# Routing of tokens to experts: sums over tiles on TensorE, places compared column by column, one product moved to ScalarE

**Profiler page.** One profiled execution on the slowest core, in us unless ns is written; L12 is line 12 of the kernel. 1 busy time (PEld: TensorE's weight loads), 2 busy tenths in 40 slices (PEclk: granted clock), 3 DMA queues, 4 the chain that ended last, 5 costly groups with the idle time before them and its releaser, 6 DMA issues. The chain is left out here.

```text
span 2077.8 us, 35152 instructions
## 1 busy us (share of the span) xinstructions
PE 1883.8 (91%) x12240; PEld 1099.7 (53%) x12241; DVE 1300.3 (63%) x2293; ACT 1028.6 (50%) x2008; POOL 520.4 (25%) x871
## 2 busy tenths in 40 slices
PE   8799999788689999959999999987988999995996
PEld 4344446333579999934232222253453444475995
DVE  4588874686633333367888888555587888744113
ACT  3356665577212222243677777754643666641334
POOL 3201114342233333223000000223253111143551
PEclk9899999899689999989999999998998999997998
DMA  7634403510911111055311121055035344051224
GB/s 180 143 87 67 66 3 84 118 33 9 367 49 35 34 35 33 29 162 128 68 32 32 32 46 18 1 126 107 17 79 128 49 63 63 2 203 34 71 70 145
DMA packets 99099, 158.20 MB, mean 76 GB/s; under 512 B 31447, under 2 KB 79063, under 8 KB 93783
## 3 DMA queue, kind: packets, MB, share of 16 engines
q1 hardware_dynamic: 87122, 131.79, 27.5%
q0 software_dynamic: 7488, 20.46, 3.1%
q10 hardware_dynamic: 4352, 4.20, 0.6%
HBM read 110.67 MB, written 44.72 MB: 75 GB/s over the span
## 5 line engine op out<-in xcount | busy, mean ns | idle before, releaser
L1933 ACT ACTIVATE arena<-psum 128x512 f32<-128x512 f32 (+1 forms) x1120 | 577.5, 590 | 305.6 <-PE psum L1879 210.3
L1678 DVE TENSOR_REDUCE arena<-psum 128x1 f32<-128x1024 f32 (+7 forms) x384 | 431.4, 1160 | 86.9 <-PE psum L1636 50.5
L1879 PE MATMUL psum<-arena 99*128 99x512 bf16 (+7 forms) x1280 | 369.4, 353 | 4.4 <-ACT arena L1933 2.1
L1636 PE MATMUL psum<-arena 96*128 96x512 bf16 (+7 forms) x1280 | 351.3, 358 | 23.9 <-SPq L2678 10.1
L2400 PEld LDWEIGHTS psum<-arena 128*128 128x128 f32 x2340 | 277.2, 194 | 7.4 <-ACT arena L2447 3.4
L1897 PE MATMUL psum<-arena 128*32 128x512 f32 (+3 forms) x2560 | 279.8, 537 | 0.7 <-ACT arena L1933 0.7
L2400 PE MATMUL psum<-arena 128*128 128x128 f32 x2340 | 278.3, 277 | 2.0 <-ACT arena L2447 1.4
L2493 DVE COPY arena<-arena 128x1536 f32 (+1 forms) x117 | 97.1, 831 | 285.0 <-PE psum L2400 282.5
L1664 DVE CUSTOM_DVE_ANT_0 arena<-psum,arena 128x1024 bf16<-128x1024 f32 (+3 forms) x224 | 217.6, 1021 | 53.3 <-PE psum L1636 53.0
L1879 PEld LDWEIGHTS psum<-arena 99*128 99x128 bf16 (+1 forms) x1280 | 120.5, 99 | 212.3 <-ACT arena L1933 120.7
L1636 PEld LDWEIGHTS psum<-arena 96*128 96x128 bf16 (+1 forms) x1280 | 109.3, 100 | 192.7 <-DVE arena L1678 44.3
(11 more groups left out here) (214 smaller groups left out, 2330.2 us busy)
## 6 DMA issues: line engine op xcount, KB each, us to landing
arena<-k_parts SPq DMA_DIRECT2D x144, 128.0 KB
q_halves<-arena SPq DMA_DIRECT2D x80, 192.0 KB, 2.9
arena<-q_halves SPq DMA_DIRECT2D x40, 384.0 KB, 4.9
arena<-in_L_ffn_up SPq DMA_DIRECT2D x8, 1408.0 KB, 17.6
arena<-q_halves SPq DMA_DIRECT2D x40, 256.0 KB, 5.3
k_parts<-arena SPq DMA_DIRECT2D x48, 192.0 KB, 3.2
arena<-in_L_ffn_down SPq DMA_DIRECT2D x9, 1024.0 KB, 13.3
arena<-y_rows SPq DMA_DIRECT2D x32, 256.0 KB, 4.3
```

The source lines that it names most:

```text
L1636: last = nc.tensor.matmul(dst[:, base + lo:base + hi], q[0:rows, qh, h, qb % 4 * P:qb % 4 * P + P], k[0:rows, h, key0 + lo:key0 + hi], sta ...
L1678: nc.vector.tensor_reduce(dst, src, AX.X, ALU.max).then_inc(t("taken"), 1)
L1879: last = nc.tensor.matmul(b[:, at0:at0 + width], kk[0:rows, h, kb * P:kb * P + P], q[0:rows, qh, h, c0:c1], start=True, stop=diag is None)
L1933: nc.scalar.activation(probs[k % at.ahead][:, heads[0]:heads[-1] + 1, c0:c1], bank[st_bank[no % 3]][:, 0:len(heads) * width].rearrange("p ...
```

**Timings so far.**

| what | value |
|---|---|
| time, median of 3 runs | 2089.47 us (2083.3 to 2092.75) |
| span of the profiled execution | 2077.8 us |
| PE busy | 1883.8 us, 91% |
| DVE busy | 1300.3 us, 63% |
| ACT busy | 1028.6 us, 50% |
| POOL busy | 520.4 us, 25% |

**Computes.**

```python
def _moe(h, gate_w, w1, w2):              # layer 1; layer 0 chooses in the same way
    t = h.reshape(B * S, D)
    logits = t @ gate_w
    top_v, top_i = jax.lax.top_k(logits, TOP_K)
    gates = jax.nn.softmax(top_v, axis=-1)
    combine = jnp.zeros((T, N_EXP), t.dtype).at[jnp.arange(T)[:, None], top_i].add(gates)
    hid = jax.nn.silu(jnp.einsum('td,edh->teh', t, w1))
    ye = jnp.einsum('teh,ehd->ted', hid, w2)
    out = jnp.einsum('te,ted->td', combine, ye)
```

**Change tried.** The counts summed over the tiles and lanes now come from one reduction of the counts in PSUM. The counts of earlier tiles are added on TensorE: after the product with `lower`, 15 products with ones accumulate into the same PSUM region, each over all later tiles. The first tiles come from one product with a triangle `earlier` made by GpSimd, and one reduction. `at_pos` is made by 32 `tensor_scalar` operations, one for each column of `pos_f`, where four `tensor_tensor` operations made it, and TensorE is released every 4 columns where it was every 8. The `signed` copy with the lane's number is made by ScalarE.

```diff
--- before.py
+++ after.py
@@ -2140,12 +2140,15 @@
                 return scratch[:, n * NT * NX:n * NT * NX + NT * k].rearrange("p (t e) -> p t e", t=NT)
 
             lg, tmp, oh1, lg2, oh2, ex, pos = (tile_of(n) for n in range(7))
-            acc = scratch[:, 8 * 128:8 * 128 + (NT + 1) * NX].rearrange("p (t e) -> p t e", t=NT + 1)
-            acc2 = scratch[:, 17 * 128:17 * 128 + (NT + 1) * NX].rearrange("p (t e) -> p t e", t=NT + 1)
+            sums = scratch[:, 8 * 128:8 * 128 + NX]
+            earlier, before_it = (scratch[:, 17 * 128 + n * 64:17 * 128 + n * 64 + 64]
+                                  .rearrange("p (e f) -> p e f", e=NX) for n in range(2))
             small = scratch[:, 10 * 128:11 * 128]
             m1, m2, mr, e2, den, s1 = (small[:, n * NT:n * NT + NT] for n in range(6))
             few = scratch[:, 11 * 128:11 * 128 + 64]
             tiles_f, tiles_i, start, base = (few[:, n * 8:n * 8 + 8] for n in (0, 1, 2, 3))
+            oh_both = scratch[:, 2 * 128:6 * 128].rearrange("p (k n) -> p k n", k=2)[:, :, 0:NT * NX]\
+                .rearrange("p k (t e) -> p k t e", t=NT)
             tiles_i = tiles_i.bitcast(I32)
             ohb = scratch[:, 12 * 128:12 * 128 + 64].bitcast(BF16)
             cmp = scratch[:, 13 * 128:13 * 128 + NTILE * (NX - 1)].rearrange("p (n e) -> p n e", n=NTILE)
@@ -2160,7 +2163,7 @@
             both = buf(2 * NT * NX).rearrange("p (k t e) -> p k t e", k=2, t=NT)
             slot_f, tile_f, kt_f = (buf(2 * NT) for _ in range(3))
             slot_i, tile_i, kt_i = (buf(2 * NT).bitcast(I32) for _ in range(3))
-            pos_b = buf(NT).bitcast(BF16)
+            pos_f = small[:, 6 * NT:8 * NT]
             at_pos = buf(2 * NT * P // 2).bitcast(BF16).rearrange("p (n q) -> p n q", n=2 * NT)
             at_tile = buf(2 * NT * NTILE // 2).bitcast(BF16).rearrange("p (n i) -> p n i", n=2 * NT)
             signed = buf(2 * NT * NTILE).bitcast(BF16).rearrange("p (n k i) -> p n k i", n=2 * NT, k=2)
@@ -2198,47 +2201,34 @@
                     V.tensor_tensor(ex, lg, over_e(m1), ALU.subtract).then_inc(t("ex_in"), 1)
                 V.tensor_tensor(e2, m2, m1, ALU.subtract).then_inc(t("ex_in"), 1)
                 dve.wait_ge(t("rank_ps"), 1)
-                V.memset(acc[:, 0, :], 0.0).then_inc(t("zero"), 1)
-                then(V.tensor_copy(acc[:, 1:NT + 1, :].rearrange("p t e -> p (t e)"), bank[0][:, 0:P]))
-                src, dst = acc, acc2
-                d = 1
-                while d < NT:
-                    V.tensor_copy(dst[:, 0:d + 1, :], src[:, 0:d + 1, :]).then_inc(t("zero"), 1)
-                    then(V.tensor_tensor(dst[:, d + 1:NT + 1, :], src[:, d + 1:NT + 1, :], src[:, 1:NT + 1 - d, :],
-                                         ALU.add))
-                    dve.wait_ge(t("zero"), 1 + d.bit_length())
-                    src, dst, d = dst, src, 2 * d
-                sums = src
-                then(V.tensor_scalar(tiles_i, sums[:, NT, :], float(P - 1), None, ALU.add))
+                then(V.tensor_reduce(sums, bank[2][:, 0:P].rearrange("p (t e) -> p e t", t=NT), AX.X, ALU.add))
+                then(V.tensor_scalar(tiles_i, sums, float(P - 1), None, ALU.add))
                 then(V.tensor_scalar(tiles_i, tiles_i, 7, None, ALU.arith_shift_right))
                 then(V.tensor_copy(tiles_f, tiles_i))
-                then(V.memset(start[:, 0:1], 0.0))
-                for e in range(NX - 1):
-                    then(V.tensor_tensor(start[:, e + 1:e + 2], start[:, e:e + 1], tiles_f[:, e:e + 1], ALU.add))
+                dve.wait_ge(t("counts"), 1)
+                then(V.tensor_tensor(before_it, earlier, tiles_f.unsqueeze(1).to_broadcast([P, NX, NX]), ALU.mult))
+                then(V.tensor_reduce(start, before_it, AX.X, ALU.add))
                 then(V.tensor_scalar(base, start, float(P), None, ALU.mult))
-                then(V.tensor_tensor(pos.rearrange("p t e -> p (t e)"), bank[0][:, P:2 * P],
-                                     sums[:, 0:NT, :].rearrange("p t e -> p (t e)"), ALU.add))
-                then(V.tensor_tensor(pos, pos, base.unsqueeze(1).to_broadcast([P, NT, NX]), ALU.add))
-                for k, oh in enumerate((oh1, oh2)):
-                    V.tensor_tensor(both[:, k], pos, oh, ALU.mult).then_inc(t("both"), 1)
-                dve.wait_ge(t("both"), 2)
+                dve.wait_ge(t("rank_ps"), 2)
+                then(V.tensor_tensor(pos, bank[0][:, 0:P].rearrange("p (t e) -> p t e", t=NT),
+                                     base.unsqueeze(1).to_broadcast([P, NT, NX]), ALU.add))
+                then(V.tensor_tensor(both, pos.unsqueeze(1).to_broadcast([P, 2, NT, NX]), oh_both, ALU.mult))
                 then(V.tensor_reduce(slot_f, both.rearrange("p k t e -> p (k t) e"), AX.X, ALU.add))
                 then(V.tensor_copy(slot_i, slot_f))
                 then(V.tensor_scalar(tile_i, slot_i, 7, None, ALU.arith_shift_right))
                 then(V.tensor_copy(tile_f, tile_i))
-                dve.wait_ge(t("counts"), 4)
-                V.scalar_tensor_tensor(out=pos_b, in0=tile_f, scalar=float(-P), in1=slot_f, op0=ALU.mult, op1=ALU.add)\
-                    .then_inc(t("pos"), 1)
-                then(V.tensor_tensor(at_tile, tile_no.unsqueeze(1).to_broadcast([P, 2 * NT, NTILE]),
-                                     tile_f.unsqueeze(2).to_broadcast([P, 2 * NT, NTILE]), ALU.is_equal))
-                V.tensor_scalar(signed[:, :, 0, :], at_tile, lane_f, None, ALU.mult).then_inc(t("signed"), 1)
+                dve.wait_ge(t("counts"), 5)
+                V.scalar_tensor_tensor(out=pos_f, in0=tile_f, scalar=float(-P), in1=slot_f, op0=ALU.mult, op1=ALU.add)\
+                    .then_inc(t("cells"), 1)
+                V.tensor_tensor(at_tile, tile_no.unsqueeze(1).to_broadcast([P, 2 * NT, NTILE]),
+                                tile_f.unsqueeze(2).to_broadcast([P, 2 * NT, NTILE]), ALU.is_equal).then_inc(t("cells"), 1)
+                dve.wait_ge(t("cells"), 2)
                 V.tensor_tensor(signed[:, :, 1, :], at_tile, kt_f.unsqueeze(2).to_broadcast([P, 2 * NT, NTILE]),
                                 ALU.mult).then_inc(t("signed"), 1)
-                dve.wait_ge(t("pos"), 1)
-                for c in range(4):
-                    V.tensor_tensor(at_pos[:, 8 * c:8 * c + 8, :], count_b.unsqueeze(1).to_broadcast([P, 8, P]),
-                                    pos_b[:, 8 * c:8 * c + 8].unsqueeze(2).to_broadcast([P, 8, P]), ALU.is_equal)\
-                        .then_inc(t("at_pos"), 1)
+                for n in range(2 * NT):
+                    last = V.tensor_scalar(at_pos[:, n, :], count_b, pos_f[:, n:n + 1], None, ALU.is_equal)
+                    if n % 4 == 3:
+                        last.then_inc(t("at_pos"), 1)
                 then(V.tensor_tensor(cmp, tile_no.unsqueeze(2).to_broadcast([P, NTILE, NX - 1]),
                                      start[:, 1:NX].unsqueeze(1).to_broadcast([P, NTILE, NX - 1]), ALU.is_ge))
                 then(V.tensor_reduce(te_f, cmp, AX.X, ALU.add))
@@ -2261,12 +2251,17 @@
 
             def pe_prog(pe):
                 pe.wait_ge(t("oh"), 1)
-                nc.tensor.matmul(bank[0][:, 0:P], onesb, ohb, start=True, stop=True)
-                nc.tensor.matmul(bank[0][:, P:2 * P], lower, ohb, start=True, stop=True).then_inc(t("rank_ps"), 1)
+                nc.tensor.matmul(bank[2][:, 0:P], onesb, ohb, start=True, stop=True).then_inc(t("rank_ps"), 1)
+                nc.tensor.matmul(bank[0][:, 0:P], lower, ohb, start=True, stop=False)
+                for n in range(NT - 1):
+                    last = nc.tensor.matmul(bank[0][:, (n + 1) * NX:P].rearrange("p (t e) -> p t e", e=NX), onesb,
+                                            ohb[:, n * NX:n * NX + NX].unsqueeze(1).to_broadcast([P, NT - 1 - n, NX]),
+                                            start=False, stop=(n == NT - 2))
+                last.then_inc(t("rank_ps"), 1)
                 pe.wait_ge(t("signed"), 2)
-                for c in range(4):
+                for c in range(8):
                     pe.wait_ge(t("at_pos"), c + 1)
-                    for n in range(8 * c, 8 * c + 8):
+                    for n in range(4 * c, 4 * c + 4):
                         last = nc.tensor.matmul(bank[1][:, 0:2 * NTILE], at_pos[:, n, :],
                                                 signed[:, n].rearrange("p k i -> p (k i)"),
                                                 start=(n == 0), stop=(n == 2 * NT - 1))
@@ -2276,20 +2271,28 @@
                 for n, v in enumerate(([ex] if soft_all else []) + [e2]):
                     act.wait_ge(t("ex_in"), n + 1)
                     nc.scalar.activation(v, v, ACT.Exp).then_inc(t("ex_out"), 1)
+                act.wait_ge(t("counts"), 5)
+                act.wait_ge(t("cells"), 2)
+                nc.scalar.activation(signed[:, :, 0, :], at_tile, ACT.Copy, scale=lane_f).then_inc(t("signed"), 1)
 
             def pool_prog(pool):
+
```

(8 more changed lines are left out.)

**Predicted.** VectorE's chain was taken to bound each routing stage. Savings of 3.0 + 0.46 + 1.4 = 4.9 us in the second layer and 4.9 to 5.7 us in the first, about 10.3 us together, gave 2079 us, range 2071 to 2087 us.

**After the run.** The kernel needs nearly the same time, 0.44% less.

| kernel | median | runs | ratio to the kernel before | as time |
|---|---|---|---|---|
| before | 2083.04 us | 8 | | |
| changed | 2075.69 us | 8 | 0.9956 [0.9938, 0.9975] | 9.2 us less [5.2, 12.9] |
| changed, once more | 2078.8 us | 12 | 0.9982 [0.9969, 0.9996], 29 runs of before | 3.7 us less [0.8, 6.5] |

The times in the last column are 1 minus the ratio, times the median before (2083.04 us in the first comparison, 2081.5 us in the second). The kernel is faster, in both comparisons clear of zero, by 0.4% and by 0.2%; the two differ by more than half of the larger gain.

What follows compares the result with a forecast made beforehand.

Steps and rivals of the forecast that it cites:

- What bounds the stage: Each routing stage: VectorE's chain sets the end while TensorE idles for the fetch, so savings come off almost one for one.
- Sums and first tiles, second layer: Second layer, ohb to the slots' reduction: 6.27 us falls to 3.3 us with eight dependent operations left, saving 3.0 us.
- The same in the first layer: First layer, ohb to the slots' reduction: 3.0 us saved, 0.8 us more if the stall beside GpSimd's memset goes.
- Product on ScalarE: Each routing stage: the lane product moved to ScalarE runs beside VectorE's other product, saving 0.46 us.
- The comparisons: Each routing stage: 32 operations of 0.09 to 0.11 us, 3.2 us in all against 4.62 us, saving 1.4 us.
- Nothing else changes: Outside the two routing stages: nothing in the rest of the kernel changes.
- The fear that the comparisons cost 0.35 us each: Each routing stage: comparisons take 11.2 us for 4.6 us, kernel 2096 us; chance 0.04 for slower by over 0.5%.

**Why the prediction was right in its direction and wrong in two of its terms.**

The prediction was 2079 us with 10.3 us saved: 3.0 us in each layer from the sums and first tiles, up to 0.8 us more in the first layer, 0.46 us in each from the product moved to ScalarE, and 1.4 us in each from the comparisons. Measured were 2075.69 us against 2083.04 us, ratio 0.9956 [0.9938, 0.9975] or 9.2 us, and in a second comparison ratio 0.9982 [0.9969, 0.9996] or 3.7 us. **The main cause of the gain is the shorter chain of dependent VectorE operations for the sums over tiles and the first tiles.** With this part of the change alone the two routing stages, from the operation that makes ohb (the chosen experts as ones and zeros) to the one that gives x_id (the numbers of the rows to fetch), were 5.3 us shorter than before (4.9 us with the whole change), and the kernel took 2075.83 us against 2081.5 us (ratio 0.998 [0.9966, 0.9994]).

- **What bounds the stage: right.** TensorE waits for the fetch of the first rows, which waits for VectorE's chain. Its wait for the fetch stayed at 6.2 to 6.3 us in the first layer and went from 5.0 to 5.3 us in the second, and its first product of the experts came 2.19 and 2.85 us sooner after ohb, where the chain up to x_id was 2.04 and 2.87 us shorter.
- **Sums and first tiles, second layer: right in size, by a count that was one short.** 3.0 us were forecast, and the stretch from ohb to the slots fell from 6.27 to 3.20 us, by 3.07 us. The forecast put eight dependent operations between the first product and the reduction that gives the slots; there are nine, which take 2.46 us from start to start, 0.27 us each. The 15 extra products ended 0.79 us before they were needed.
- **The same in the first layer: mis-sized.** 3.0 to 3.8 us were forecast, the latter if a stall beside GpSimd's memset went away; 2.23 us came. The stall grew: in the kernel before it made this stretch 0.76 us longer than in the second layer (7.03 against 6.27 us), now 1.60 us (4.80 against 3.20 us). The memset runs from 557.83 to 559.63 us, and a tensor_scalar over 8 elements that starts at 557.89 us ends at 559.65 us, 1.76 us where it takes 0.17 us in the second layer. With the memset moved behind the first fetches it took 0.17 us and the whole stage 14.15 in place of 15.75 us. The error was to price the stall by whether the old copy remained; what counts is which VectorE operation comes while the memset runs, and how early in it. Before, the wait began 0.78 us into the memset, now 0.06 us. The Trainium skill, "SBUF — State Buffer", section "SBUF: two separate sides", says that VectorE and GpSimd share a pair of ports under an exclusive lock, and that a VectorE operation in a 2-port mode waits for a whole GpSimd instruction that got the pair first. The trace agrees as far as it can: the operation ends 0.02 us after the memset does, but no row names its mode.
- **Product on ScalarE: right.** 0.46 us were forecast, 0.45 and 0.46 us came.
- **The comparisons: wrong in sign, the largest miss.** A gain of 1.4 us was forecast in each stage from 0.09 to 0.11 us an operation; the 32 operations start 0.163 us apart and take 5.20 us, 0.66 us more than the 4.54 us of the four. With the four put back and the rest of the change kept, the stages were 0.65 and 0.64 us shorter. They do run several elements at a time, as was said, but most of the cost does not depend on the number of elements. The estimate took the spacing of 0.09 us from an operation over 39 columns that has no scalar in memory. Measured by groups of 32, a comparison with a column as its scalar starts every 0.163 us, over half the columns every 0.146 us, and with a constant every 0.102 us. The first two give 0.26 ns a column and, if a straight line joins them, 0.13 us that is fixed. A third form fits them: the old product on VectorE, with its scalar in memory, held the engine for 0.46 us; at 0.26 ns its 1,248 columns account for 0.33 us of it, and 0.13 us is left. This is the cost that 32 operations pay 32 times. The Trainium skill, "VectorE: DVE Perf Modes", section "The perf-mode tier table", has tensor_scalar on bf16 in SBUF at 4×, and the fp32 tensor_tensor of 2,048 elements at 1× with 2293 ns, which is an estimate of 1.12 ns an element. The 0.26 ns a column agrees with it: it is about a quarter of that.
- **Nothing else changes: right in cause, but the scatter is larger than the gain of routing.** The stages give 4.9 us in the traces, or 5.2 us (2.26 and 2.92 us) when counted from the last copy of the logits to TensorE's first product of the experts. The stretch between them, with no edit in it, took 1298.4 us in the kernel before and 1300.5 and 1304.2 us in two traces of the changed kernel. The first comparison's 9.2 us is above the 4.9 us, which lies just under its interval [5.2, 12.9]; the repeat, 3.7 us [0.8, 6.5], holds it. That the predicted 2079 us came close is luck: its 10.3 us were twice what the stages gave, and they were taken from 2089.47 us, a median of three runs, where the eight runs of the comparison gave 2083.04 us. A start too high by 6.4 us and a gain too large by 5.4 us nearly cancel, since 2083.04 less 4.9 is 2078.1 us; that 2075.69 us were measured is the scatter again. The granted clock goes with the scatter (12 runs of the changed kernel: five shortest at 0.947 to 0.951, five longest at 0.944 to 0.947); whether it causes the scatter, and what sets it off in one run and not in another, stays open.
- **The fear that the comparisons cost 0.35 us each** did not come true. At 0.163 us they take back 1.3 us of the two stages' gain and not all of it.

**What to carry to other kernels.**

In a chain of small dependent operations count the operations, since each of them cost about 0.2 us here with 1 element as with 32: seven additions of one element took 1.32 us, one product and one reduction in their place 0.51 us. Before one broadcast operation is split into many narrow ones with a scalar each, take the fixed cost of such an operation from a row of the same form, with the scalar in memory, and multiply by the count: 0.13 us times 32 was 4.2 us, nearly all that the four wide operations took. A filler job of GpSimd belongs where VectorE waits anyhow, and the new place has to be looked at as well: with the memset moved from VectorE's chain to just behind the first fetches the routing stage was 1.60 us shorter, but TensorE's first product with the expert weights came only 0.34 us sooner after ohb, since it now waited for a VectorE copy that started later. A place that keeps the 1.60 us was not tried.

**What the runs showed that had not been expected.**

- A scalar read from memory in place of a constant makes a VectorE tensor_scalar of 128 bf16 columns start every 0.163 in place of 0.102 us, a difference of 0.06 us; comparison and multiplication cost the same.
- GpSimd's memset held a VectorE operation over 8 elements for 1.6 us, though the memset only writes. A VectorE copy out of PSUM over 128 elements, which in the kernel before started at 558.28 us within the memset's 557.81 to 559.61 us, took 0.28 us, as it does in the second layer where no memset runs.
- The same routing stage repeats to 0.01 us from run to run, while 1,300 us of code between two such stages varied by 5.8 us between the kernel before and two traces of the changed kernel: a gain of this size is sized by the trace of its stage, where two comparisons of medians gave 9.2 and 3.7 us for one change.
